# Sixty-four rows in the score and attention products of an audio tower, without the products of ones beside the later scores

## The chip, the cores and the metric

The kernel runs on the eight cores of one Trainium2 chip, two dies of four cores each. Every core takes four of the 32 batches and does the whole network on them with its own copy of the weights; the cores exchange nothing. The time is the device time of one launch in microseconds (us), which the slowest core sets.

## What is computed

Each batch is 375 rows of 128 numbers. The reference does, in this order:

```python
qkv = (x @ qkv_w + qkv_b)                    # 8 heads of 16
scores = q @ k.T * scale                     # per head, 375 x 375
M = max(scores, -1) - mean(scores, -1)
row_sel = the 93 rows of largest M per head
attn = softmax(where(row_sel, scores, -1e9)) # rows not chosen get the mean of v
x = layernorm(x + attn @ v @ out_w + out_b)
x = layernorm(x + gelu(x @ w1 + b1) @ w2 + b2)
x = layernorm(elu(maxpool(conv1d(x))))       # 375 rows become 188
h = x + distance_attention(layernorm(x))
h = h + mixture_of_8_experts(layernorm(h))   # best 2 of 8, 128 -> 512 -> 128
```

The output has 4 x 188 x 128 numbers a core.

## The kernel before, in words

Everything is written by hand with semaphores. Each engine has one program, and its order comes from a table of words (`ORDERS`, from line 71): a letter is a stage and a digit a batch or a group, and each time a word comes up, the next step of that stage is put on the engine. An engine works in that order and waits wherever a step's semaphore isn't there.

For the change the stages matter that make and use the **stacks**. Scores are wanted more exactly than one product of rounded numbers gives, so q and k of a head are each split into a rounded part and a remainder (`project`, lines 444 to 479). A product with a 0/1 matrix (`stack`, lines 482 to 497) then lays three copies of 16 rows on top of each other, 48 rows a head; two heads stand one above the other, head j from row 64j. ScalarE writes them to SBUF (line 828) and adds a bias that is 1 in row 48 of each half and 0 elsewhere. Rows 49 to 63 of a half are zero. Tiles of batches 0 and 1 are the first group's stacks, those of 2 and 3 the second's.

`scores` (lines 499 to 513) has 12 units a batch, each 125 query rows of two heads: two products over rows 0 to 47 of each half, one per PSUM bank, and then a maximum on VectorE (line 1065). Bank pairs alternate, so unit n waits for the maximum of unit n-2. `choose` takes two batches together: the maxima are turned by TensorE (line 522) and copied to rows (line 1073), and twelve rounds of "eight largest, then strike them out" on VectorE (lines 1078 and 1082) find the 93 chosen rows. The negated maxima go to DRAM and back (SyncE's DMAs, lines 420 and 425) into row 48 of the stacks of q. `attention` (lines 538 to 581) then does the products again over 49 rows (line 562), where row 48 of k holds ones and so adds the shift; ScalarE takes the exponential (line 854), and four heads at a time are multiplied with v (line 575). In the words of this text a score unit is s0 to s47 (s24 to s47 are those of batches 2 and 3), and an attention unit of a batch is T0 to T11.

`keep_warm` (line 436) is a product of ones, 128 rows by 376 columns of fp32, whose result nobody reads; it comes ahead of units that tables name: `WARM_UNITS` (line 60) for the scores, `WARM_ROUNDS` for the choice, `WARM_T` for the attention products. `set_lambda` (line 1155) is five tiny VectorE steps for the second attention; they stand where the first word `k0` stands in VectorE's table.

Of the kernel before, what the change touches and what calls it, by code (L numbers as in the profile page):

```python
# [7 lines left out]
ACT = mybir.ActivationFunctionType  # L8
AX = mybir.AxisListType
F32 = mybir.dt.float32  # L10
F32R = mybir.dt.float32r

NCORES = 8
BATCHES, N, C = 32, 375, 128
B = BATCHES // NCORES
G = 2
BG = B // G

H, DK = 8, 16
HP = H // 2  # L20
TOP = max(1, min(int(N * 0.25), N - 1))
ROUNDS = (TOP + 7) // 8
NE = N + 1
NT, TP = 3, 125
UNITS = HP * NT
# [13 lines left out]
K3 = 3 * DK  # L39
SHIFT = K3  # L40
HALF = 64
CHOICES = ((0, 2), (2, B))
CHOICE_OF = [k for k, (first, end) in enumerate(CHOICES) for _ in range(first, end)]
# [6 lines left out]
STACK_BANKS = (6, 7)  # L50
# [6 lines left out]
WARM_TURN = (0, 0, 0, 0)  # L57
WARM_V = (0, 0, 0, 0)
WARM_PAIR = ((), (), (), ())
WARM_UNITS = ((),(),(2,6,10),(2,6,10))  # L60
WARM_ROUNDS = ((1,3,5,7,9,11),())
WARM_T = ((0,4,8),(0,4,8),(),())

# [42 lines left out]
    "POOL":  # L106
# [4 lines left out]
    "DVE":  # L111
# [10 lines left out]
}  # L122


# [14 lines left out]

def shape_constants():  # L140

    k = np.zeros((128, 1), np.float32)
    k[[SHIFT, HALF + SHIFT]] = 1.0
    return k


def stacking():
# [11 lines left out]
def audio_tower(nc, a, out):  # L159
    with ExitStack() as ctx:  # L160
        def sb(name, shape, dt=F32):
            return ctx.enter_context(nc.sbuf_tensor(name, shape, dt))
# [6 lines left out]
        def sem(name):  # L169
            return ctx.enter_context(nc.semaphore(name))  # L170
# [12 lines left out]
        moeT = sb("moeT", [128, NB])  # L183
        gated = sb("gated", [128, NB])
        gateT = [sb(f"gateT{b}", [E, NB]) for b in range(B)]
        one_col = sb("ones_of_shifts", [128, 1])
        bv_col = sb("bv_col", [128, 1])
        bo_bc = sb("bo_bc", [128, C])
        wo = sb("wo", [128, C])
# [123 lines left out]
        s_lam_done = sem("s_lambda_scales")  # L313
        s_end = sem("s_zero_columns")
        s_one = sem("s_ones_of_shifts")
        s_xb = sem("s_output_bias_added")
        A = {n: sem("A_" + n) for n in
             "x_turned xT xneg xcT q_proj k_proj v_proj q_hi k_hi v q_rem k_rem q_lo k_lo pair stack scores maxed".split()}
# [59 lines left out]
        def _(sp):  # L378
# [1 line left out]
            sp.dma_start(early[:, 0:P_W], a["early"][:, 0:P_W]).then_inc(s_id, 16)  # L380
            sp.dma_start(early[:, P_W:], a["early"][:, P_W:]).then_inc(s_w0, 16)
            sp.dma_start(sel_f[:], a["stacking"]).then_inc(s_stk, 16)
            sp.dma_start(one_col[:], a["consts"]).then_inc(s_one, 16)
            for b in range(1, B):
                sp.dma_start(x[0:TP, b], xd[b]).then_inc(s_x[b], 16)
            for dst, src in const_loads:
# [29 lines left out]
            def choose(g):  # L416
                first, end = CHOICES[g]
                of_heads = shift_dram[g].rearrange("(b p j) n -> j b p n", b=end - first, p=HP)
                sp.wait_ge(T["negated"], g + 1)
                sp.dma_start(shift_dram[g], neg[0:H * (end - first)].bitcast(F32)).then_inc(T["shifts_stored"], 16)  # L420
                sp.wait_ge(T["shifts_stored"], 16 * (g + 1))
                sp.wait_ge(A["stack"], HP * end)
                for j in range(2):
                    row = HALF * j + SHIFT
                    sp.dma_start(stacks[g][row:row + 1, :, :, 0, 0:N].bitcast(F32), of_heads[j:j + 1]).then_inc(T["shifts"], 16)
                yield
# [5 lines left out]
        def _(pe):  # L432
# [66 lines left out]
            def scores(b):  # L499
                for unit in range(UNITS):  # L500
                    n = UNITS * b + unit
                    if n >= 2:
                        pe.wait_ge(A["maxed"], n - 1)
                    p, t = divmod(unit, NT)
                    pe.wait_ge(A["stack"], HP * b + p + 1)
                    if unit in WARM_UNITS[b]:
                        keep_warm(score_banks(n))
                    for j in range(2):
                        rows = slice(HALF * j, HALF * j + K3)
                        last = mm(ps[0:TP, score_banks(n) + j, 0:NE], stack_of(b, p, 0)[rows, TP * t:TP * t + TP],  # L510
                                  stack_of(b, p, 1)[rows, :], start=True, stop=True)
                    last.then_inc(A["scores"], 1)
                    yield
# [24 lines left out]
            def attention(b):  # L538
# [8 lines left out]
                def T_(u):  # L547
                    j, k = divmod(u, 2)
                    q, t = divmod(j, NT)
                    if u == 0:  # L550
                        pe.wait_ge(T["shifts"], 32 * (CHOICE_OF[b] + 1))
                        if b == 0:
                            pe.wait_ge(A["stack"], HP * B)
                    if u == 1 and b == BG:
                        pe.wait_ge(A["maxed"], UNITS * B)
                    if set_free(u):
                        pe.wait_ge(W["exp"], set_free(u))
                    if u in WARM_T[b]:
                        keep_warm(turned_banks(b, u))
                    for i in range(2):  # L560
                        rows = slice(HALF * i, HALF * i + SHIFT + 1)
                        last = mm(ps[0:TP, turned_banks(b, u) + i, 0:NE], stack_of(b, 2 * q + k, 1)[rows, TP * t:TP * t + TP],  # L562
                                  stack_of(b, 2 * q + k, 0)[rows, :], start=True, stop=True)
                    last.then_inc(W["st"], 1)
# [215 lines left out]
        def _(act):  # L780
# [40 lines left out]
                yield  # L821

            def stack(b):
                if b == 0:
                    act.wait_ge(s_one, 16)
                for p in range(HP):
                    act.wait_ge(A["pair"], HP * b + p + 1)
                    fn(stacks[b // BG][:, b % BG, p], ps[:, STACK_BANKS[0]:STACK_BANKS[1] + 1, 0:NE], ACT.Identity,  # L828
                       bias=one_col[:]).then_inc(A["stack"], 1)
                    yield  # L830

            def choose(g):
# [510 lines left out]
```

## Time and profile before

| | us |
|---|---|
| median of 3 runs | 270.69 (269.79 to 270.99) |
| the profiled execution | 270.68 |
| its span, core 0, the slowest | 268.8 |
| shortest span of a core (core 5) | 266.2 |

So 1.9 us of the profiled execution lie outside the span of its slowest core. Over that span TensorE is busy for 93%, VectorE for 63%, ScalarE for 61% and GpSimd for 12%. The page of the profile gives busy shares, the span in 40 slices and the chain of work that ended last; the trace behind it gives single instructions with their start, their length and what ended the idle time before them. A matmul of fp32 shows as two records, one of fp32r as one.

### The profile page before, as it was taken

To read this page: it belongs to the slowest core of one execution; us is meant where nothing else is said; L and a number is where in the kernel's file an instruction comes from. 1 tells how busy PE (TensorE), PEld (TensorE's weight loads), DVE (VectorE), ACT (ScalarE), POOL (GpSimd) and SP (SyncE) were. 2 spreads that over 40 slices of the span, in tenths; PEclk is the share of its full clock that TensorE was granted. 3 is DMA by queue.
4 is the path that set the end of the run, shared out by engine and by line. 5 is a ranking of instruction groups with operands and counts; after the bars stand their busy time and mean duration, and the time that the engine had idled before them with its cause. 6 is when DMAs were issued, how large, how long until landed. Compare 5 with 4: busy or idle time off the path is not lost.

```text
span 268.8 us, 4244 instructions; the slowest of 8 cores (266.2 to 268.8 us)
## 1 busy us (share of the span) xinstructions
PE 249.9 (93%) x1468; PEld 179.4 (67%) x1468; DVE 170.5 (63%) x516; ACT 162.9 (61%) x357; POOL 31.1 (12%) x57
## 2 busy tenths in 40 slices
PE   8799997989999688998999899999999999999991
PEld 4465765434444334434764697689899999999991
DVE  1278879998897997551687763658766554532331
ACT  2786675444456566596798468665665565556550
POOL 8140100001002001113022210202011001000000
PEclk9999999999999998899999999999999999999998
DMA  4459950000000000000000032000060005041000
GB/s 110 113 129 261 268 120 8 2 0 0 2 0 0 2 7 1 0 2 0 0 1 4 1 27 91 0 2 0 1 126 8 0 3 115 14 73 59 0 4 14
DMA packets 11037, 10.56 MB, mean 39 GB/s; under 512 B 3292, under 2 KB 7688, under 8 KB 11016
## 3 DMA queue, kind: packets, MB, share of 16 engines
q1 hardware_dynamic: 11016, 10.29, 15.8%
q8 instruction: 12, 0.20, 0.3%
q14 instruction: 9, 0.07, 0.1%
HBM read 9.83 MB, written 0.46 MB: 38 GB/s over the span
## 4 chain that ended last, share of the span: by engine, by line
PE 74%; DVE 14%; ACT 8%; issue 2%; POOL 0%; ACTq 0%; POOLq 0%
PE ps L751 15%; PE ps L737 15%; DVE choose_work L1082 5%; PE ps L510 5%; PE ps L439 4%; DVE top_v L1078 4%; PE ps L656 4%; PE ps L494 4%; ACT ex L854 3%; PE ps L575 3%; PE ps L635 3%; PE ps L562 3%; PE ps L639 3%; DVE maxes L1065 2%; PE ps L704 1%
## 5 line engine op out<-in xcount | busy, mean ns | idle before, releaser
L961 ACT ACTIVATE moe_hidden<-ps,mb 128x188 f32<-128x188 f32 x128 | 45.6, 413 | 27.4 <-PE ps L737 27.4
L737 PE MATMUL ps<-h2nT,mw 128*128 128x188 f32 x256 | 51.4, 324 | 0.0
L751 PE MATMUL ps<-moe_hidden,mw 128*128 128x188 f32 x256 | 51.0, 324 | 0.0
L1065 DVE TENSOR_REDUCE maxes<-ps 125x2 f32<-125x750 f32 x48 | 43.4, 934 | 11.8 <-PE ps L510 11.3
L854 ACT ACTIVATE ex<-ps 125x750 f32<-125x750 f32 x48 | 37.2, 799 | 20.9 <-PE ps L562 20.7
L737 PEld LDWEIGHTS ps<-h2nT,mw 128*128 128x128 f32 x256 | 42.2, 190 | 0.5
L751 PEld LDWEIGHTS ps<-moe_hidden,mw 128*128 128x128 f32 x256 | 41.9, 190 | 0.7 <-DVE moeT L1273 0.2
L1005 POOL TENSOR_TENSOR rstd<-veps,mhalf 94x2 f32<-94x2 f32 (+1 forms) x20 | 15.3, 769 | 134.7 <-DVE veps L1109 134.7
L1273 DVE SCALAR_TENSOR_TENSOR gated<-ps,mb,gate_bc 128x188 f32<-128x188 f32 x28 | 11.5, 411 | 19.7 <-PE ps L751 19.1
L439 PE MATMUL ps<-ones_f 128*128 128x376 f32 x44 | 21.1, 578 | 1.5 <-POOL ones_f L982 1.2
L575 PE MATMUL ps<-ex,v 125*32 125x375 f32 x192 | 19.8, 490 | 0.1
L891 ACT ACTIVATE hT<-ps,b 128x375 f32<-128x375 f32 x16 | 9.2, 573 | 12.6 <-PE ps L635 12.5
L635 PE MATMUL ps<-x1c,w 128*128 128x375 f32 x32 | 14.0, 518 | 2.9 <-ACT hT L891 2.8
L439 PEld LDWEIGHTS ps<-ones_f 128*128 128x128 f32 x44 | 8.2, 214 | 7.5 <-issue 4.2
L639 PE MATMUL ps<-hT,w 128*128 128x375 f32 x32 | 11.0, 484 | 1.3 <-ACT hT L891 1.3
L1078 DVE MAX8 top_v<-choose_work 16x8 f32<-16x375 f32 x22 | 11.8, 537 | 0.5
L1082 DVE MATCH_REPLACE8 choose_work<-top_v,choose_work 16x375 f32<-16x375 f32 x22 | 11.5, 521 | 0.0
L1277 DVE TENSOR_TENSOR moeT<-moeT,gated 128x188 f32<-128x188 f32 x28 | 9.9, 354 | 1.0
L562 PE MATMUL ps<-stacks_of_first_group 49*125 49x376 f32 x48 | 9.6, 397 | 0.8 <-ACT ex L854 0.5
L656 PE MATMUL ps<-hT,conv_w 128*128 128x375 f32 x24 | 10.1, 567 | 0.2 <-ACT hT L902 0.2
L828 ACT ACTIVATE stacks_of_first_group<-ps,ones_of_shifts 128x752 fp32r<-128x752 f32 x8 | 7.1, 885 | 5.0 <-PE ps L494 5.0
L510 PE MATMUL ps<-stacks_of_second_group 48*125 48x376 f32 x48 | 9.6, 403 | 0.5 <-DVE maxes L1065 0.5
(193 smaller groups left out, 376.4 us busy)
## 6 DMA issues: line engine op xcount, KB each, us to landing
mw<-in_W SPq DMA_DIRECT2D x1, 2048.0 KB, 11.0
gate_bc<-gate_scratch SPq DMA_DIRECT2D x4, 376.0 KB, 6.3
gate_bc<-gate_scratch SPq DMA_DIRECT2D x4, 282.0 KB, 5.8
x<-in_x SPq DMA_DIRECT2D x4, 187.5 KB
w<-in_ffn_w SPq DMA_DIRECT2D x2, 256.0 KB, 3.3
gate_bc<-gate_scratch SPq DMA_DIRECT2D x4, 94.0 KB, 4.7
out<-h SPq DMA_DIRECT2D x4, 94.0 KB
stacking_loaded<-in_stacking SPq DMA_DIRECT2D x1, 256.0 KB, 5.3
```

The source lines that it names most:

```text
L439: mm(ps[:, bank, 0:NE], ones_f[:, 0:128], ones_f[:], start=True, stop=True)
L510: last = mm(ps[0:TP, score_banks(n) + j, 0:NE], stack_of(b, p, 0)[rows, TP * t:TP * t + TP], stack_of(b, p, 1)[rows, :], start=True, stop= ...
L575: last = mm(ps[32 * i:32 * i + 32, 4, 0:N], v4[b][0:TP, t, QH * q + i, :], ex[0:TP, j % EX, i, 0:N], start=(t == 0), stop=(t == NT - 1))
L635: mm(ps[:, banks[f % len(banks)], 0:N], w1[:, 128 * f:128 * f + 128], x1T[w], start=True, stop=True).then_inc(W[f"f{f}"], 1)
L656: last = mm(ps[:, X, 0:N], cw[:, k, :], x2p[w][:, k:k + N], start=(k == 1), stop=(k == 2))
L737: last = mm(ps[:, ring_bank(done), NB * k:NB * k + NB], mw1[:, e, 128 * f:128 * f + 128], h2nT[b][:], start=True, stop=True)
L751: last = mm(ps[:, output_bank(b, e), 0:NB], mw2[:, e, f, :], mh[e % 2][:, f, :], start=(f == 0), stop=(f == NF - 1))
L854: fn(ex[0:TP, j % EX, 2 * k:2 * k + 2, 0:N], ps[0:TP, turned_banks(b, u):turned_banks(b, u) + 2, 0:N], ACT.Exp, scale=1.0 / float(np.sqrt( ...
L961: fn(mh[e % 2][:, f, :], ps[:, ring_bank(2 * done + half), NB * k:NB * k + NB], ACT.Relu, bias=mb1[:, NF * e + f:NF * e + f + 1]).then_inc ...
L1065: vv.tensor_reduce(maxes[0:TP, t, b, 2 * p:2 * p + 2], ps[0:TP, bank:bank + 2, 0:N], AX.X, ALU.max).then_inc(A["maxed"], 1)
L1078: single(vv.max(top_v[rows], src[rows]))
L1082: single(vv.match_replace(dst[rows], top_v[rows], src[rows], -BIG))
```

## The change

All products over a half of a stack, in `scores` and in `attention`, take 64 rows (lines 509 and 561 before). For this row 48 must be zero during the scores: ScalarE copies the stacks without a bias, and the ones of k's row 48 come later, by two DMAs a group from a rounded row of ones, after the last maximum of the group. The row is loaded as 1 x 375 instead of 128 x 1 and rounded by one ScalarE step. The six products of ones of `WARM_UNITS` are gone. The tables of VectorE and GpSimd are new; those of TensorE, ScalarE and SyncE are as they were.

```diff
-WARM_UNITS = ((),(),(2,6,10),(2,6,10))
+WARM_UNITS = ((),(),(),())
...
     "DVE":
-    "s0 s0 s0 k1 s0 s0 s0 s0 s0 s0 s0 s0 s0 s1 s1 s1 s1 s1 s1 s1 s1 s1 s1 s1 s1 k0 k0 k0 s2 c0 c0 c0 c0 c0 c0 c0 c0 "
+    "s0 s0 s0 s0 s0 s0 s0 s0 s0 s0 m0 s0 s0 s1 s1 s1 s1 s1 s1 k0 s1 s1 s1 k0 s1 s1 s1 s2 c0 c0 c0 c0 c0 c0 c0 c0 c0 "
...
-    k = np.zeros((128, 1), np.float32)
-    k[[SHIFT, HALF + SHIFT]] = 1.0
-    return k
+    return np.ones((1, N), np.float32)
...
-        one_col = sb("ones_of_shifts", [128, 1])
+        one_row = sb("ones_of_shifts", [1, N])
+        one_rounded = sb("rounded_ones_of_shifts", [1, N], F32R)
...
@@ SyncE, choose(g)
+                sp.wait_ge(A["maxed"], UNITS * end)
+                if g == 0:
+                    sp.wait_ge(s_one_r, 1)
+                for j in range(2):
+                    row = HALF * j + SHIFT
+                    sp.dma_start(stacks[g][row:row + 1, :, :, 1, 0:N].rearrange("o b p n -> o (b p) n").bitcast(F32),
+                                 one_rounded[:, None, :].to_broadcast([1, BG * HP, N]).bitcast(F32)).then_inc(T["shifts"], 16)
                 sp.wait_ge(T["negated"], g + 1)
                 sp.dma_start(shift_dram[g], neg[0:H * (end - first)].bitcast(F32)).then_inc(T["shifts_stored"], 16)
                 sp.wait_ge(T["shifts_stored"], 16 * (g + 1))
-                sp.wait_ge(A["stack"], HP * end)
...
@@ TensorE, scores(b)
-                        rows = slice(HALF * j, HALF * j + K3)
+                        rows = slice(HALF * j, HALF * j + HALF)
...
@@ TensorE, attention(b)
-                        pe.wait_ge(T["shifts"], 32 * (CHOICE_OF[b] + 1))
+                        pe.wait_ge(T["shifts"], 64 * (CHOICE_OF[b] + 1))
...
-                        rows = slice(HALF * i, HALF * i + SHIFT + 1)
+                        rows = slice(HALF * i, HALF * i + HALF)
...
@@ ScalarE, stack(b)
-                if b == 0:
+                if b == 1:
                     act.wait_ge(s_one, 16)
+                    fn(one_rounded[:], one_row[:], ACT.Copy).then_inc(s_one_r, 1)
                 for p in range(HP):
                     act.wait_ge(A["pair"], HP * b + p + 1)
-                    fn(stacks[b // BG][:, b % BG, p], ps[:, STACK_BANKS[0]:STACK_BANKS[1] + 1, 0:NE], ACT.Identity,
-                       bias=one_col[:]).then_inc(A["stack"], 1)
+                    fn(stacks[b // BG][:, b % BG, p], ps[:, STACK_BANKS[0]:STACK_BANKS[1] + 1, 0:NE], ACT.Copy).then_inc(A["stack"], 1)
```

On TensorE only the six products of ones go. Two of them stood here, before: score units are lines 510 and attention units lines 562, the turned values of a batch line 596, the output turn line 602.

```order
126 L510 MATMUL ps<-stacks_of_second_group 125x376 x2
127 L575 MATMUL ps<-ex,v 32x375 x8
128 L510 MATMUL ps<-stacks_of_second_group 125x376 x2
129 L596 MATMUL ps<-early,av_1 125x68 x3
130 L439 MATMUL ps<-ones_f 128x376
131 L562 MATMUL ps<-stacks_of_first_group 125x376 x2
132 L510 MATMUL ps<-stacks_of_second_group 125x376 x2
133 L439 MATMUL ps<-ones_f 128x376
134 L510 MATMUL ps<-stacks_of_second_group 125x376 x2
```

and now (each line number is six higher):

```order
121 L516 MATMUL ps<-stacks_of_second_group 125x376 x2
122 L581 MATMUL ps<-ex,v 32x375 x8
123 L516 MATMUL ps<-stacks_of_second_group 125x376 x2
124 L602 MATMUL ps<-early,av_1 125x68 x3
125 L445 MATMUL ps<-ones_f 128x376
126 L568 MATMUL ps<-stacks_of_first_group 125x376 x2
127 L516 MATMUL ps<-stacks_of_second_group 125x376 x4
```

The product of ones of the attention unit stays, that ahead of the score unit (s42 hereafter) is gone.

On VectorE, from the score maxima of the first two batches through the first choice, before:

```order
3 L1065 TENSOR_REDUCE maxes<-ps 125x2 x24
4 L1158 TENSOR_SCALAR lam<-lam 128x1
...
8 L1162 TENSOR_SCALAR lam<-lam 128x1
9 L1065 TENSOR_REDUCE maxes<-ps 125x2
10 L1073 COPY choose_rows<-ps 16x375
...
27 L1065 TENSOR_REDUCE maxes<-ps 125x2 x2
...
30 L1065 TENSOR_REDUCE maxes<-ps 125x2
...
33 L1065 TENSOR_REDUCE maxes<-ps 125x2
...
36 L1065 TENSOR_REDUCE maxes<-ps 125x2 x4
```

and now:

```order
3 L1071 TENSOR_REDUCE maxes<-ps 125x2 x18
4 L1164 TENSOR_SCALAR lam<-lam 128x1
...
8 L1168 TENSOR_SCALAR lam<-lam 128x1
9 L1071 TENSOR_REDUCE maxes<-ps 125x2 x7
10 L1079 COPY choose_rows<-ps 16x375
...
27 L1071 TENSOR_REDUCE maxes<-ps 125x2 x2
...
34 L1071 TENSOR_REDUCE maxes<-ps 125x2 x6
```

The five steps of lambda move from behind the maximum of s23 to behind that of s17, and two maxima (s27 and s28) move from between the ninth, tenth and eleventh rounds to behind the eleventh. Further on, some pieces of the later batches' layernorms and of the experts' sums trade places with a neighbour.

On SyncE the two DMAs of ones of each group stand ahead of the store of the negated maxima:

```order
27 L424 DMA stacks_of_first_group<-rounded_ones_of_shifts 1x8x375 x2
28 L427 DMA shift_scratch<-negated_rows 16x375
29 L431 DMA stacks_of_first_group<-shift_scratch 1x8x375 x2
30 L424 DMA stacks_of_second_group<-rounded_ones_of_shifts 1x8x375 x2
31 L427 DMA shift_scratch<-negated_rows 16x375
32 L431 DMA stacks_of_second_group<-shift_scratch 1x8x375 x2
```

Before, rows 27 and 30 were not there.

## Rows read from the trace of the kernel before

**Rows 1.** The page: busy time of each engine.

```profile
PE 249.9 (93%) x1468; PEld 179.4 (67%) x1468; DVE 170.5 (63%) x516; ACT 162.9 (61%) x357; POOL 31.1 (12%) x57
```

**Rows 2.** Core 0 in three stretches: from:to length, busy by engine, granted clock.

```profile
59.70:85.60 25.90, 24.91 (x162) 11.61 (x163) 22.03 (x42) 12.74 (x19) 2.52 (x3) 1.00 0.00 1
85.60:102.70 17.10, 13.62 (x74) 5.90 (x72) 15.69 (x46) 10.43 (x17) 0.85 (x1) 1.00 0.02 4
38.80:59.70 20.90, 17.99 (x83) 9.46 (x84) 19.92 (x47) 10.64 (x15) 0.00 (x0) 1.00 0.02 3
```

**Rows 3.** The chain that ended last: start, length, what.

```profile
63.57 0.83 PE ps L439 x2
...
81.53 0.83 PE ps L439 x2
...
105.70 3.81 PE ps L656 x6
...
172.49 2.52 PE ps L639 x8
...
189.86 1.89 PE ps L656 x6
```

**Rows 4.** TensorE in order of time: score unit s31, with its wait in brackets.

```profile
59.70 0.43 PE L510 MATMUL ps<-stacks_of_second_group 48*125 48x376 f32 x2 [0.54 <-DVE maxes L1065]
```

**Rows 5.** Groups of 59.7 to 85.6: count, busy, mean ns, idle before and its releaser.

```profile
L1065 DVE TENSOR_REDUCE maxes<-ps 125x2 f32<-125x750 f32 x18 | 16.4, 934 | 2.6 <-PE ps L510 2.4
L854 ACT ACTIVATE ex<-ps 125x750 f32<-125x750 f32 x14 | 11.1, 795 | 11.8 <-PE ps L562 11.7
```

**Rows 6.** VectorE in order of time: maxima, lambda, maxima s37 to s40, both choices' first copies.

```profile
30.39 3.48 DVE L1065 TENSOR_REDUCE maxes<-ps 125x2 f32<-125x750 f32 x4 [0.50 <-PE ps L510]
...
39.80 0.15 DVE L1158 TENSOR_SCALAR lam<-lam 128x1 f32<-128x1 f32 x1
...
41.48 0.53 DVE L1073 COPY choose_rows<-ps 16x375 f32<-16x375 f32 x1
...
69.09 0.94 DVE L1065 TENSOR_REDUCE maxes<-ps 125x2 f32<-125x750 f32 x1 [0.37 <-PE ps L510]
...
71.08 2.63 DVE L1065 TENSOR_REDUCE maxes<-ps 125x2 f32<-125x750 f32 x3
...
86.08 0.54 DVE L1073 COPY choose_rows<-ps 16x375 f32<-16x375 f32 x1 [1.05 <-PE ps L522]
```

**Rows 7.** TensorE in order of time, score units s19 and s20, and the first turn of maxima.

```profile
34.13 0.61 PE L510 MATMUL ps<-stacks_of_first_group 48*125 48x376 f32 x4
...
40.95 0.48 PE L522 MATMUL ps<-early,maxes 125*16 125x125 f32 x3
```

**Rows 8.** Groups over the span: products over 48 and over 49 rows.

```profile
L510 PE MATMUL ps<-stacks_of_second_group 48*125 48x376 f32 x48 | 9.6, 403 | 0.5 <-DVE maxes L1065 0.5
L562 PE MATMUL ps<-stacks_of_second_group 49*125 49x376 f32 x48 | 8.8, 409 | 0.2 <-ACT ex L854 0.2
```

**Rows 9.** SyncE's DMA issues of the first choice, in order of time.

```profile
42.58 0.35 SPq L420 DMA_DIRECT2D shift_scratch<-negated_rows  x1
44.11 1.41 SPq L425 DMA_DIRECT2D stacks_of_first_group<-shift_scratch  x2
```

**Rows 10.** Windows of cores 0 and 3 around their lower clock; columns as in rows 2.

```profile
102.40:105.80 3.40, 2.60 (x19) 1.77 (x17) 3.17 (x12) 2.28 (x6) 0.14 (x1) 0.98 0.01 2
105.80:109.20 3.40, 3.40 (x6) 1.96 (x7) 0.30 (x1) 1.74 (x3) 0.00 (x0) 0.52 0.00 0
...
96.80:100.20 3.40, 2.24 (x21) 0.99 (x23) 3.19 (x14) 1.68 (x3) 0.00 (x0) 1.00 0.04 7
100.20:103.60 3.40, 3.32 (x17) 1.75 (x18) 2.37 (x9) 1.28 (x2) 0.85 (x1) 0.50 0.01 2
```

**Rows 11.** Spans and mean granted clock of cores 0 and 1.

```profile
core 0: 268.8 us, clock 0.989
core 1: 267.6 us, clock 0.998
```

More of the change, by code:

```diff
@@ L315, in audio_tower @@
         s_one = sem("s_ones_of_shifts")
+        s_one_r = sem("s_rounded_ones")
         s_xb = sem("s_output_bias_added")
@@ L382, in _ @@
             sp.dma_start(sel_f[:], a["stacking"]).then_inc(s_stk, 16)
-            sp.dma_start(one_col[:], a["consts"]).then_inc(s_one, 16)
+            sp.dma_start(one_row[:], a["consts"]).then_inc(s_one, 16)
             for b in range(1, B):
```

24 rows, old and new, of the table ORDERS are left out of this document.

## The prediction

> **What bounds the kernel now.** First the busy shares [rows 1]: TensorE is busy for 93% of the span, but a share over the whole span hides where it waits. So next the chain that ended last, in order of time, and then the engines' busy times in the stretches between which that chain changes hands [rows 2]. From 38.8 to 59.7 us it is VectorE's: 19.92 of 20.9 us busy with the first choice and a few maxima; TensorE has 2.9 us to spare. From 59.7 to 85.6 it is TensorE's, 24.91 of 25.9 us busy with the scores of batches 2 and 3 and the attention of batches 0 and 1. VectorE is busy for 22.03 us there, so it is close behind. From 85.6 to 102.7 it is VectorE's again, the second choice. Behind that the chain stays with TensorE, with short steps of the others, to the end.
>
> Of the six removed products of ones the chain holds four, 0.83 us each, the first at 63.57 and the last at 81.53 [rows 3]. The other two, ahead of s26 and s30, stand in VectorE's stretch; at its end TensorE even waits 0.54 us for a maximum before s31 [rows 4].
>
> The clock: every core of this run has the full 2.4 GHz level nearly throughout. Cores 0 and 3 fall to 1.2 GHz once, core 3 for longer. Core 0 does so at 105.8 us [rows 10], in the first convolution, which takes 3.81 us on the chain where the same work takes 1.89 later [rows 3]. Ahead of a fall TensorE was not idle: 2.60 of 3.40 us on core 0 and 2.24 of 3.40 on core 3 [rows 10], and what it did there was attention units, products with v, small products and turns by the identity. Cores 0 and 1 differ by 1.2 us of span [rows 11], core 1 having no fall; so I price one fall at 1.2 us, with 1.9, the convolution's loss, as its other end.
>
> **The change part by part.**
>
> *Four products off TensorE's chain.* 4 x 0.83 = 3.3 us go from TensorE's stretch. It doesn't all arrive at the second choice, since two others come to the fore. VectorE's 18 maxima there waited for TensorE for 2.6 us in all [rows 5]; that is all they can come forward by. Step by step: without the product before s34, all of TensorE's order behind it is about 0.8 earlier. Without the one before s38, 1.6, but from 69.09 to 73.71 VectorE works without a pause (a maximum, four steps of batch 0's division, three maxima [rows 6]), and s39 and s40 need banks that these maxima free; the maxima are only some 0.75 earlier, s40 and the first attention unit of batch 1 1.1. Without the product before s42, 1.5 rather than 1.9, because attention units of batches 0 and 1 share a pair of banks and each waits for the exponential before it, 795 ns [rows 5]. Without the one before s46, about 2.0, at T5 of batch 1 and at s47. The last maximum and the turn of the maxima follow. Term: -2.0 us; its ends are 0 (VectorE takes it all) and -3.3.
>
> The Trainium skill says that changing the tiling mode of the array, not just the tile, drains it (TensorEngine Tiling (Array Packing), Key Properties); a full-height product between two half-height ones would pay that twice. The trace has a product of ones at 0.83 us on the chain, and 2.52 us for four fp32 products of 375 columns in a row, 0.63 each [rows 3]. With the excess of 0.20 left behind the term before VectorE's share would be 4 x 0.63 = 2.5 us rather than 3.3.
>
> *Two products off VectorE's stretch.* 0: the choice rounds hide them, and VectorE's order decides when s31 can run.
>
> *Maxima s27 and s28 behind the eleventh round.* VectorE's sum up to the maximum of s29 is the same. But s29 and s30 now wait for these maxima, so they run just ahead of their own, at about 58.0 and 59.0 us. s31 still waits for the maximum of s29, which ends where it did. 0.1 us at most; I take 0.
>
> *Lambda's five steps moved.* Each takes 0.15 us, with gaps some 0.85 together from 39.80 on, and one maximum more follows. But the copy of the choice's rows at 41.48 also waits for TensorE's turn of the maxima, done at 40.95 + 0.48 = 41.43 [rows 6, 7]. So their going brings 0.1. In their new place, after the maximum of s17, they push that of s18 by some 0.9, from an end at 33.87 (30.39 + 3.48) to 34.8 [rows 6]. TensorE's s20, at about 34.4 now, needs it, since s18 and s20 share banks [rows 7]. That is 0.4 later on TensorE's own chain, with no pause to absorb it, and the choice starts 0.4 later less the 0.1. Term: +0.4; ends +0.8 (the whole of the five steps) and -0.1.
>
> *64 rows.* A product over 49 rows takes 409 ns, one over 48 rows 403 [rows 8]. Both lie in a half of the array and both stream 376 columns; I take 0 for 64 rows. Ends: 0 to +6 ns for each of the 96 pairs, 0.6 us, with the difference of those rows taken at its worst.
>
> *Stacks copied without bias, the row of ones rounded, two DMAs a group.* ScalarE saves some tens of ns on each of 16 copies, which TensorE's chain doesn't see: 0, with 0.3 gained as an end. The rounding is one small step in a ScalarE pause. SyncE is free from the maximum of s23, done when lambda's steps begin at 39.80 [rows 6], until the negated maxima at 42.58 [rows 9]. Two DMA issues of the same shape took 1.41 us, so the new ones are out by 41.3, and nothing queued behind them is late: 0. In the second group ScalarE's negation, which the store waits for, stands behind more work, so there is more room. If the ones landed late instead, the first attention unit would be late, with VectorE's rounds as cover.
>
> *Later exchanges on VectorE.* They lie where TensorE sets the pace; 0, within 0.3 either way.
>
> **Sum.** -2.0 + 0.4 = -1.6 us against the profiled execution, 270.68, which is the median of the runs (270.69). That gives **269.1 us**, with falls of the clock as before.
>
> **The rivals.**
>
> *A. 64 rows keep the clock up, everywhere.* If the chip takes a half filled to 64 rows for more work than one filled to 48 or 49, the falls behind the second choice go too, since attention units are part of what ran ahead of them. For it: TensorE was busy and the clock still fell [rows 10], so being busy isn't all that counts. Against it: only a few attention units lie in such a stretch. Time: 269.1 - 1.2 = 267.9.
>
> *C. One more fall on the slowest core.* With the products of ones gone, TensorE has some 7 us of scores, attention units and products with v with none between them, from T8 of batch 0 to T0 of batch 1, and behind that scores, units and turns. That resembles what ran ahead of the falls, only closer packed. One fall costs 1.2: 270.3.
>
> *D. The clock stays low among the scores.* The same mechanism, but the level doesn't come back before the second choice. In 59.7 to 85.6 TensorE has 1 us idle [rows 2], so nothing hides it. A fall as long as core 0's, 3.4 us [rows 10], loses at most 1.7 there; it decides from the second fall on: 269.1 + 2 x 1.7 = 272.5. With the level low for all of the stretch's 22.6 us it would lose up to 11, some 280. For it: no row shows the stretch without them, and the falls [rows 10] came after stretches without them. Against: TensorE is nearly without a pause in it.
>
> The Trainium skill has it that activity releases the clock, and that a turn by the identity doesn't count as busy in the same way (TensorE: Matmul & The Clock Gate, Parts 1 and 4). The trace agrees in so far as turns ran ahead of both falls, and it would point to C or D where turns and half-height products stand without products of ones: 270.3 or 272.5 instead of 269.1.
>
> *E. VectorE takes all of it.* The first term is 0: 271.1, the same as now within the noise. Against: 2.6 us of its waits ended with TensorE [rows 5].
>
> **How the numbers follow.** The forecast (call it B) 0.38, A 0.28, C 0.18, D 0.10, E 0.06. The likeliest is B, 269.1, whose own range with its ends is 268.3 to 270.0. The range of 8 in 10 leaves out D and the lower tip of A: 267.5 to 271.2. A measurement of this kernel can tell about 0.5%, 1.35 us, from no change: faster is below 269.3, slower above 272.0. Faster: 0.27 of A, 0.26 of B, 0.03 of C: 0.56. Slower: D's 0.08 and little else: 0.09. Same: 0.35.
>
> **What would show it.** In the changed profile: the second choice's copy of rows (86.08 now on core 0 [rows 6]) at 84.5; the first choice's copy (41.48) at 41.8; VectorE's idle time before maxima in the score stretch well below 2.6 us; products over 64 rows at 400 to 410 ns; the DMAs of ones issued and gone before the store. A is shown by a granted clock of 1.00 on all cores, C or D by 0.50 somewhere between 60 and 86 us. The prediction is wrong if the second choice starts no earlier at an undisturbed clock, or if the time goes above 272.

## The result, and the profile after

| | before | after |
|---|---|---|
| median of 6 runs each on one chip, us | 270.64 (269.12 to 270.99) | 274.53 (271.06 to 279.87) |
| the profiled execution, us | 270.68 | 271.06 |
| its span, core 0, the slowest, us | 268.8 | 269.0 |

The change makes the kernel slower, by 1.4% in the medians; the ratio is 1.0112 with a 95% interval of 1.0066 to 1.0157. Ratios here leave out runs that lie more than 1.5% above the fastest of their kernel or in which one die was over 1% slower than the other, and the counts of cores below leave out the eight runs of 293 us and more, in which two or more neighbouring cores lost over 20 us; where a kernel's own falls of the clock reach that far, the median over all runs, shown beside, is the better guide. A **fall** is a stretch in which a core's TensorE is granted 1.2 instead of 2.4 GHz. The profiled execution is the fastest of the six. Page, busy times and granted clock, which answer to [rows 1]:

```profile
PE 246.4 (92%) x1456; PEld 177.0 (66%) x1456; DVE 170.6 (63%) x516; ACT 162.0 (60%) x358; POOL 31.1 (12%) x57
...
PEclk9999999986999999999999999999999999999998
```

TensorE has 3.5 us less to do, and the clock has a dent in slices 9 and 10 (6.7 us each, so about 54 to 67 us) that the forecast didn't have. The spans and clocks of the cores, with [rows 11]:

```profile
core 0: 269.0 us, clock 0.984
core 1: 267.7 us, clock 0.988
core 2: 266.2 us, clock 0.995
core 3: 267.6 us, clock 0.997
core 4: 268.6 us, clock 0.987
```

Cores 0, 1, 4 and 7 fall to 1.2 GHz, beginning between 58.8 and 60.4 us, three of them for 3.4 us and core 0 for 6.8. Windows of core 0, which fell, and of core 2, which didn't (columns as in [rows 2]):

```profile
56.00:58.00 2.00, 1.24 (x6) 0.37 (x4) 1.97 (x4) 0.80 (x1) 0.00 (x0) 1.00 0.00 0
58.00:60.00 2.00, 1.74 (x10) 0.77 (x14) 2.00 (x3) 0.80 (x1) 0.00 (x0) 0.71 0.00 0
60.00:62.00 2.00, 2.00 (x13) 0.69 (x6) 0.61 (x2) 0.33 (x1) 0.00 (x0) 0.50 0.00 0
62.00:64.00 2.00, 2.00 (x6) 0.79 (x6) 1.91 (x5) 0.46 (x1) 0.00 (x0) 0.50 0.00 0
64.00:66.00 2.00, 2.00 (x14) 0.38 (x10) 1.24 (x3) 0.98 (x2) 0.00 (x0) 0.58 0.00 0
...
56.00:58.00 2.00, 1.28 (x6) 0.37 (x4) 1.97 (x4) 0.80 (x1) 0.00 (x0) 1.00 0.00 0
58.00:60.00 2.00, 1.69 (x14) 0.63 (x14) 2.00 (x4) 0.80 (x1) 0.00 (x0) 1.00 0.00 0
```

Both cores did the same work at the same pace up to 58 us; one fell, the other not. VectorE is busy without a pause there, and TensorE waits for it, unit by unit. TensorE of core 0 in order of time:

```profile
56.37 0.43 PE L568 MATMUL ps<-stacks_of_first_group 64*125 64x376 f32 x2
57.18 0.44 PE L516 MATMUL ps<-stacks_of_second_group 64*125 64x376 f32 x2 [0.38 <-DVE maxes L1071]
58.02 0.44 PE L516 MATMUL ps<-stacks_of_second_group 64*125 64x376 f32 x2 [0.41 <-DVE maxes L1071]
58.30 0.33 PE L568 MATMUL ps<-stacks_of_first_group 64*125 64x376 f32 x2
58.87 0.68 PE L516 MATMUL ps<-stacks_of_second_group 64*125 64x376 f32 x2 [0.24 <-DVE maxes L1071]
```

These are s29, s30 and s31. The product of ones ahead of s30, which is gone, stood in just these pauses. On the undisturbed core 2 the two first copies of the choices, as in [rows 6]:

```profile
40.69 0.54 DVE L1079 COPY choose_rows<-ps 16x375 f32<-16x375 f32 x1 [0.26 <-PE ps L528]
...
84.31 0.54 DVE L1079 COPY choose_rows<-ps 16x375 f32<-16x375 f32 x1 [0.95 <-PE ps L528]
```

From copy to copy it takes 43.62 us there, on all four cores without a fall 43.6; before it was 86.08 - 41.48 = 44.60, and 44.57 to 44.60 on all eight cores. So the stretch gained 1.0 us. A core with a short fall has 45.0 (cores 1, 4, 7), core 0 with the longer one 46.45. In the other five runs the lowest mean clock of a core was 0.969 to 0.941, against 0.984 in this one: longer falls than this profile shows.

Why 1.0 and not 2.0: groups between 59.7 and 85.6 of core 2, with [rows 5], and the attention units of core 1 before, which had no fall:

```profile
L1071 DVE TENSOR_REDUCE maxes<-ps 125x2 f32<-125x750 f32 x18 | 16.2, 931 | 2.0 <-PE ps L516 1.8
...
L568 PE MATMUL ps<-stacks_of_first_group 64*125 64x376 f32 x28 | 5.7, 407 | 2.5 <-ACT ex L860 2.5
```

```profile
L562 PE MATMUL ps<-stacks_of_first_group 49*125 49x376 f32 x28 | 5.5, 387 | 0.5 <-ACT ex L854 0.5
```

TensorE's wait for the exponentials went from 0.5 to 2.5 us. VectorE's waits for TensorE only went from 2.6 to 2.0. The two cores reach this stretch up to 1 us apart, but from the first copy to the second the waits for the exponentials are the same 0.5 and 2.5.

Last, behind the second choice, VectorE of core 2:

```profile
223.55 0.41 DVE L1279 SCALAR_TENSOR_TENSOR moeT<-ps,mb,gate_bc 128x188 f32<-128x188 f32 x1 [3.52 <-DMA gate_bc<-gate_scratch]
...
225.51 0.59 DVE L1120 TENSOR_SCALAR xn<-h,mv,rstd 94x128 f32<-94x128 f32 x2
```

The new table puts the end of batch 3's last layernorm (225.51) behind the first weighed sums of batch 2's experts, which wait 3.52 us for a DMA of their weights. TensorE then waits for the layernorm's output, for 0.2 to 0.7 us on seven of the eight cores; in the profiles of e1 and e11 below, where the layernorm stands ahead, the same product waits on no core. TensorE of core 2:

```profile
226.15 0.38 PE L717 MATMUL ps<-early,xn 94*128 94x94 f32 x2 [0.59 <-DVE xn L1120]
```

### The profile page after: what moved, and what is told of

It reads as the page before. It is cut to its first block, busy times and chain, and to the rows that moved or that the text cites. A ratio compares the mean times of both kernels' runs of the same rounds, so it can differ in the third digit from the quotient of the medians.

```text
span 269.0 us, 4222 instructions; the slowest of 8 cores (266.2 to 269.0 us)
## 1 busy us (share of the span) xinstructions
PE 246.4 (92%) x1456; PEld 177.0 (66%) x1456; DVE 170.6 (63%) x516; ACT 162.0 (60%) x358; POOL 31.1 (12%) x57
## 4 chain that ended last, share of the span: by engine, by line
PE 69%; DVE 15%; ACT 9%; DMA 3%; issue 2%; POOL 0%; SPq 0%; ACTq 0%; POOLq 0%
PE ps L757 14%; PE ps L743 13%; DVE choose_work L1088 5%; DVE top_v L1084 4%; ACT ex L860 4%; PE ps L516 4%; PE ps L581 4%; PE ps L568 3%; PE ps L500 3%; PE ps L445 3%; PE ps L662 3%; PE ps L641 3%; DVE maxes L1071 3%; PE ps L645 3%; DMA gate_bc<-gate_scratch 2%
## 5 line engine op out<-in xcount | busy, mean ns | idle before, releaser
L581 PE MATMUL ps<-ex,v 125*32 125x375 f32 x192 | 21.1, 518 | 0.1
L445 PE MATMUL ps<-ones_f 128*128 128x376 f32 x32 | 15.4, 585 | 2.1 <-POOL ones_f L988 1.2
L568 PE MATMUL ps<-stacks_of_first_group 64*125 64x376 f32 x48 | 10.3, 426 | 2.8 <-ACT ex L860 2.5
L568 PEld LDWEIGHTS ps<-stacks_of_first_group 64*125 64x125 f32 x48 | 4.7, 191 | 11.3 <-ACT ex L860 6.6
L516 PE MATMUL ps<-stacks_of_second_group 64*125 64x376 f32 x48 | 9.9, 422 | 1.3 <-DVE maxes L1071 1.3
L445 PEld LDWEIGHTS ps<-ones_f 128*128 128x128 f32 x32 | 6.2, 222 | 6.4 <-issue 3.2
L516 PEld LDWEIGHTS ps<-stacks_of_second_group 64*125 64x125 f32 x48 | 4.8, 196 | 7.8 <-DVE maxes L1071 5.8
```

The lines of the kernel that those rows point to most:

```text
L445: mm(ps[:, bank, 0:NE], ones_f[:, 0:128], ones_f[:], start=True, stop=True)
L581: last = mm(ps[32 * i:32 * i + 32, 4, 0:N], v4[b][0:TP, t, QH * q + i, :], ex[0:TP, j % EX, i, 0:N], start=(t == 0), stop=(t == NT - 1))
```

## The experiments

Three things changed: the rows (with the DMAs of ones that they need), the products of ones, and the tables of VectorE and GpSimd, which go together here. All experiments, each beside the kernel before on the same chip; "low cores" counts those whose mean clock over a run was below 0.975, in the runs under 293 us (one fall of 3.4 us costs about 0.006, so these spent at least some 12 us at the lower level).

| run | rows | products of ones | table | median us | ratio (95%) | low cores |
|---|---|---|---|---|---|---|
| after | 64 | none | new | 274.53 | 1.0112 (1.0066 to 1.0157) | 7 of 48 |
| e1 | 64 | none | old | 270.87 | 1.0011 (0.9981 to 1.0042) | 4 of 88 |
| e2 | 64 | six | new | 271.63 | 1.0032 (1.002 to 1.0043) | 0 of 88 |
| e3 | 48 | none | old | 280.57 | 1.037 (1.0343 to 1.0396) | 23 of 48 |
| e4 | 48 | six | new | 271.99 | 1.0053 (1.0033 to 1.0073) | 0 of 48 |
| e5 | 64 | six | old | 270.50 | 0.998 (0.9966 to 0.9993) | 0 of 96 |
| e6 | 64 | s30 | new | 271.20 | 1.0029 (1.0013 to 1.0046) | 0 of 72 |
| e9 | 48 | none | new | 282.20 | 1.0434 (1.0408 to 1.0459) | 33 of 56 |
| **e10** | 64 | s30 | old | **268.67** | 0.9919 (0.9906 to 0.9931) | 0 of 40 |
| e14 | 48 | s30 | old | 269.10 | 0.995 (0.9933 to 0.9967) | 0 of 40 |
| e11 | 64 | none | new, rear back | 274.08 | 1.0062 (1.0022 to 1.0103) | 12 of 96 |
| e12 | 64 | none | new, front back | 272.99 | 1.0019 (0.9987 to 1.0051) | 8 of 96 |
| e13 | 64 | none | new, both back | 270.04 | 0.9979 (0.9955 to 1.0004) | 4 of 96 |
| e15 | 64 in scores | none | old | 280.19 | 1.0312 (1.0266 to 1.0358) | 13 of 48 |
| e16 | 64 in attention | none | old | 279.62 | 1.03 (1.025 to 1.035) | 33 of 64 |
| e17 | 64 | s26 | old | 277.14 | too few alike | 6 of 32 |
| e18 | 64 | s30, half height | old | 268.66 | 0.9924 (0.9903 to 0.9945) | 0 of 32 |

In the rows "48" the attention goes over 49, as before.

**Each part undone.** First the tables of VectorE and GpSimd, put back to those of before, the rest as after.

```diff
-    "s0 s0 s0 s0 s0 s0 s0 s0 s0 s0 m0 s0 s0 s1 s1 s1 s1 s1 s1 k0 s1 s1 s1 k0 s1 s1 s1 s2 c0 c0 c0 c0 c0 c0 c0 c0 c0 "
+    "s0 s0 s0 k1 s0 s0 s0 s0 s0 s0 s0 s0 s0 s1 s1 s1 s1 s1 s1 s1 s1 s1 s1 s1 s1 k0 k0 k0 s2 c0 c0 c0 c0 c0 c0 c0 c0 "
...
```

> The changed kernel (64 rows, no products of ones among the scores) with the tables of VectorE and GpSimd of the kernel before. Theory 1 (the new VectorE table makes s29 to s31 wait for maxima, and there TensorE has too little to do for the clock; the missing products alone are harmless): no core at the lower level between 56 and 86 us, the slowest core some 2 us shorter than before, 268.5 to 269.5 us. Theory 2 (the missing products of ones are the cause, wherever the maxima stand): falls between 56 and 86 us on some cores as in the changed kernel, 271 to 276 us with runs far apart.

With the old tables the time is 270.87 instead of 274.53. That isn't all the tables' own cost, since e2 takes off nearly as much in another way: it is 1.8 us of waits (below), and the rest goes with a low core in 4 of 11 runs instead of 5 of 6. Falls at 58 to 61 us stayed, short ones in the profile (cores 3, 6 and 7).

The change with its products of ones put back:

```diff
-WARM_UNITS = ((),(),(),())
+WARM_UNITS = ((),(),(2,6,10),(2,6,10))
```

> The changed kernel with its six products of ones among the scores put back (64 rows, new tables). Theory 1: the product ahead of s30 stands just where the clock fell, so it helps, but s29 to s31 still wait; 270 to 271.5 us. Theory 2: no fall between 56 and 86 us on any core, 270 to 271 us. If 64 rows count for more than 48, the falls at 100 to 109 us of the kernel before are missing here too, and the time is 269.3 to 270.

No core of 88 is low any more. The falls at 59 us come from the missing products, and 1.1 us over e5 (271.63 against 270.50, on two chips) is left for the new table.

The kernel before, with nothing done but the six products taken out:

```diff
-WARM_UNITS = ((),(),(2,6,10),(2,6,10))
+WARM_UNITS = ((),(),(),())
```

> The kernel before without its six products of ones among the scores, all else kept (48 and 49 rows, old tables). If the filled rows don't matter for the clock: the same time and the same falls as the 64-row kernel with old tables that is sent with it. If they matter: more cores at the lower level between 56 and 86 us and a longer time than that kernel, 273 us or more, and falls at 100 to 109 us besides.

10 us slower than before: over 48 and 49 rows a fall that begins at 59 or 60 us can stay, and each of the six runs has a low core. Windows of core 4, span 278.6 us:

```profile
57.50:60.00 2.50, 1.44 (x12) 0.52 (x12) 2.47 (x4) 1.06 (x2) 0.00 (x0) 0.98 0.00 0
60.00:75.00 15.00, 14.36 (x59) 6.88 (x57) 8.21 (x15) 4.68 (x7) 0.84 (x1) 0.50 0.00 0
75.00:91.00 16.00, 15.58 (x67) 7.53 (x65) 9.48 (x21) 5.04 (x7) 1.32 (x2) 0.51 0.00 1
91.00:93.00 2.00, 1.39 (x12) 0.74 (x16) 1.42 (x4) 1.01 (x2) 0.36 (x1) 1.00 0.00 0
```

TensorE is busy for 29.94 of the 31 us from 60 to 91, and keeps the level of 1.2 GHz all the while.

Only the new tables, and only the rows (e4 is before with the tables of after, e5 is e1 with `WARM_UNITS` as before):

> The kernel before with the new tables of VectorE and GpSimd, all else kept (48 and 49 rows, products of ones in). Theory 1 in its strong form (the table alone brings the fall at 59 us): falls between 56 and 66 us on some cores, over 271.5 us. Theory 2: none there, since the product of ones ahead of s30 stands in that place; 270 to 271 us, as before.

> The changed kernel with the old tables and the six products of ones: against the kernel before only the rows (and the DMAs of ones) change. If a half filled to 64 rows counts for more than one of 48 or 49, the falls at 100 to 109 us get rarer: 269.3 to 270.2 us, cores without a fall at 267 us as before. If it doesn't: 270.7, with as many falls as before.

The tables alone cost 1.3 us. The rows alone gain 0.2%. A product's length stayed (402 ns over 64 rows in the second group's scores on core 2, and 402 over 48), but short falls got rarer: a mean clock below 0.992 shows on 14 of 96 cores, and in all runs of the kernel before, beside these experiments, on 224 of 656.

**Which product.** The one ahead of s30 alone, on 64 rows with the old tables, then the same on 48 rows, and with the new tables:

```diff
-WARM_UNITS = ((),(),(),())
+WARM_UNITS = ((),(),(6,),())
```

> 64 rows, old tables, and of the six products of ones only that ahead of s30, which VectorE's rounds hide. If the fall at 59 us comes from the stretch around s30 being thin, it goes with this one product, while the gain of the other five stays: spans of 265.3 us on cores without a fall, 269.3 us, runs close together. If TensorE's later stretch (66 to 80 us) is also too thin, falls come there instead, 271 us or more in some runs.

> The kernel before (48 and 49 rows, old tables) with only the product of ones ahead of s30: the best 64-row kernel but for the rows. If the rows decide how the clock takes the score stretch without products of ones: falls between 66 and 86 us on some cores, 271.5 us or more. If the product ahead of s30 is all that matters and the rows don't: 268.5 to 269.5 us, as with 64 rows.

> The changed kernel with the one product of ones ahead of s30 put back, new tables kept. If the lack of that product makes the falls: no fall at 59 us on any core, and the time is the 268.7 us of the same kernel with old tables plus what the new tables cost, 1.0 to 1.8 us: 269.7 to 270.5 us, runs close together. If the waits of s29 to s31 make them with or without it: 272 us or more.

e10 is the fastest version but for e18, which equals it: 2.0 us better than before, 5.9 better than after. While TensorE has work its profile has no fall; on some cores the level drops at about 262 us, behind TensorE's last product, where it costs nothing. Copy to copy takes 43.6 us on all eight cores. Short falls are rarer too: 2 of 40 cores have a mean clock below 0.992, in e1 43 of 88. Core 0, where TensorE now has work at 56 to 58 us:

```profile
56.00:58.00 2.00, 1.88 (x11) 0.86 (x8) 1.94 (x4) 0.64 (x2) 0.00 (x0) 1.00 0.00 0
58.00:60.00 2.00, 1.47 (x8) 0.50 (x7) 1.93 (x5) 1.26 (x2) 0.00 (x0) 1.00 0.00 0
```

e14 against e10 prices the rows with that product in place: 0.4 us, with 18 of 40 cores below 0.992 against 2 of 40. The profile of e14 has no fall at 59 us, but short ones at 98 to 108 us (cores 1, 2 and 7) and at 76 to 79 us, among the scores (cores 4 and 6). So on 48 rows the other products of ones may have had a small use too. In e6 the same product costs time. TensorE of core 0:

```profile
58.57 0.44 PE L516 MATMUL ps<-stacks_of_second_group 64*125 64x376 f32 x2 [0.37 <-DVE maxes L1071]
59.42 0.90 PE L445 MATMUL ps<-ones_f 128*128 128x376 f32 x2 [0.41 <-DVE maxes L1071]
```

With maxima s27 and s28 behind the eleventh round, s30's bank comes free only then, and the product of ones stands behind that wait: copy to copy 44.0 us instead of 43.6 on all eight cores. e2 and e4 show it too, 44.9 against 44.6.

The counterpart of e3 with the new tables, 48 rows:

> 48 and 49 rows, no products of ones among the scores, new tables: the changed kernel but for its rows. If 64 rows are what keeps the falls at 59 us short: long falls as in the same kernel with old tables (280.6), 280 to 283 us, against the 274.5 of the changed kernel. If the new tables' waits matter more than rows: about the changed kernel's time.

282.20, another 1.6 us, and falls of up to 31 us, the first from 59 us on.

**The new table in pieces.** e11 is after with the last layernorm of batch 3 moved back ahead of the first weighed sums; e12 is after with the front moved back (lambda behind s23, maxima s27 and s28 between the rounds); e13 has both.

```diff
-    ... m2 g2 m2 m2 m2 m2 m2 m2 g2 m2 k3 m2 ...
+    ... m2 g2 m2 m2 k3 m2 m2 m2 m2 g2 m2 ...
```

```diff
-    ... s1 s1 s1 s1 s1 s1 k0 s1 s1 s1 k0 s1 s1 s1 s2 c0 c0 c0 c0 c0 c0 c0 c0 c0 s2 s2 k0 c0 k1 c0 c0 s2 ...
+    ... s1 s1 s1 s1 s1 s1 s1 s1 s1 s1 s1 s1 k0 k0 s2 c0 c0 c0 c0 c0 c0 c0 c0 c0 s2 s2 k0 c0 s2 k1 c0 s2 c0 s2 ...
```

> The changed kernel with one step of its VectorE table moved: the last layernorm of batch 3 stands ahead of the experts' first weighing of batch 2 again, as before. If that order is what cost the later part, every core without a fall is 0.9 us shorter (266.2 rather than 267.1 us); the falls at 59 us are untouched, so the median stays over 272 us. If the later loss has another cause, spans are as in the changed kernel.

> The changed kernel with the front of its VectorE table as before (lambda behind s23, the maxima of s27 and s28 between the rounds), the rest of the table new. If the front makes the falls at 59 us longer and more frequent, the share of cores with a long fall (mean clock under 0.975) drops from 7 of 48 towards the 4 of 88 of the old tables, and the median is 0.9 us over theirs, 271.8. If the falls come from the missing products alone, the share stays at about one in seven and the median at 273 to 275 us.

> The changed kernel with both parts of its VectorE table moved back (front: lambda and the maxima of s27 and s28; rear: the last layernorm of batch 3). Each alone took 0.5 us off the span of a core without a fall (267.1 to 266.6). If these two are the whole cost of the new tables, such a core is at 265.3 to 266.1 us, as with the old tables; if another exchange costs too, it stays at 266.4 or more. Falls at 59 us stay, so the median is that of the 64-row kernel with old tables or above, 270.9 to 273 us.

On cores whose clock was at least 0.998 the median span was 267.1 us after, 266.6 in e11 and in e12, 265.7 in e13, and 265.3 in e1. So each piece costs 0.5 us and both 1.4, most of the tables' 1.8. These medians are over 8 to 32 cores, on more than one chip, and that of the kernel before, 267.0 in all, is 266.8 to 267.2 from one set of runs to the next: the pieces are known to some 0.3 us. The rear in e1, core 2, with the layernorm ahead of the wait:

```profile
220.87 0.60 DVE L1120 TENSOR_SCALAR xn<-h,mv,rstd 94x128 f32<-94x128 f32 x2 [0.81 <-POOL rstd L1011]
222.22 0.41 DVE L1279 SCALAR_TENSOR_TENSOR moeT<-ps,mb,gate_bc 128x188 f32<-128x188 f32 x1 [0.75 <-DMA gate_bc<-gate_scratch]
```

The front shows in the first choice's copy: 41.55 us is its mean over the 48 cores of the profiles with the new front, 40.93 over the 96 with the old one (standard errors 0.06 and 0.05). The medians of the runs are no measure of these pieces, since long falls come and go in them; e12 still has falls on five cores.

**What keeps or ends a fall.** Only one of the two kinds of product over 64 rows, then another product of ones, then one of half height:

```diff
-                        rows = slice(HALF * i, HALF * i + HALF)
+                        rows = slice(HALF * i, HALF * i + SHIFT + 1)
```

> The run without products of ones and with the old tables, but the attention products over 49 rows again; only the scores go over 64. With 64 rows in both that run had a median of 270.9, with 48 and 49 rows 280.6. If the scores' rows are what shortens a fall that began at 59 us: 270 to 273. If the attention products' rows are: 278 to 281. If each half of them does half: 274 to 277.

```diff
-                        rows = slice(HALF * j, HALF * j + HALF)
+                        rows = slice(HALF * j, HALF * j + K3)
```

> The counterpart: 64 rows in the attention products alone, 48 in the scores, no products of ones, old tables. If the attention products' rows count: 270 to 273. If the scores' rows do: 278 to 281. Both stand in about equal numbers in the stretch from 59.7 to 85.6 us, so I expect something between for both, 273 to 277.

My guess of something between was wrong: both stay near 280. Core 7 of e16 and core 3 of e15 stay at 0.50 from 60 to 90 us. With either kind over fewer rows every run has a low core, 14 of 14; with both over 64 it is 4 of 11 (e1). So the rows decide how often a fall grows long. They don't rule it out: with 64 rows in both kinds core 3 of e11 stays at 0.50 from 60 to 90 us as well, and other cores of e15 and e16 have falls of only 3 to 7 us.

```diff
-WARM_UNITS = ((),(),(6,),())
+WARM_UNITS = ((),(),(2,),())
```

> As the best version so far (64 rows, old tables, one product of ones), but the one product ahead of s26 in place of that ahead of s30. If any product of ones in VectorE's stretch is enough: 268.7, no fall at 59 us. If the place matters, right ahead of where the falls began: as without any, 270 to 273, with falls at 59 us on two to four cores.

The place matters: as thin as without (1.43 and 1.39 us busy of 2.00 from 56 to 58 and 58 to 60 on core 2), and falls on five cores, up to 28 us long, on 64 rows. At 277.14 it is above the range I gave; four runs between 269.27 and 278.56 don't show that it is worse than e1.

```diff
-            def keep_warm(bank, n=1):
+            def keep_warm(bank, n=1, rows=128):
...
-                    mm(ps[:, bank, 0:NE], ones_f[:, 0:128], ones_f[:], start=True, stop=True)
+                    mm(ps[:, bank, 0:NE], ones_f[0:rows, 0:128], ones_f[0:rows, :], start=True, stop=True)
...
-                        keep_warm(score_banks(n))
+                        keep_warm(score_banks(n), rows=HALF)
```

> As the best version so far, but the product of ones ahead of s30 over 64 rows in place of 128: it takes the same time on TensorE, so the thin stretch is filled as before. If only TensorE's idle time matters for the falls at 59 us: 268.7 and no fall there, as with the full product. If a half-height product counts for less, as the stacks over 48 rows seem to: falls at 59 us on some cores and 270 to 273.

268.66, and no fall on any core while TensorE has work. What the product does is fill the pause; its full height isn't needed.

## Why the prediction was wrong

The forecast was 269.1 us with a range of 267.5 to 271.2; the measured median is 274.53. Most of the 5.4 us between them is the clock, the rest waits. On cores without a fall, which had 267.0 us before, the forecast stands for 265.4, and the change has 267.1: 1.7 us of waits. Of these, 1.0 is what the four products on the chain brought less than forecast, 0.5 the exchanges in the rear and 0.2 what lambda's steps cost beyond their 0.4. The other 3.7 are falls. With 1.9 us outside the span, the median run's slowest core takes 272.6 us, 5.5 above a core without a fall; before it took 268.7, 1.7 above.

**The step that failed** is "Two products off VectorE's stretch: 0, the choice rounds hide them". Their own time is hidden, as it says. But I costed only that time. The one ahead of s30 filled a stretch where TensorE has 1.2 to 1.3 us of work in 2, and held the clock. With it alone put back (e10, e14, e6) no core of 152 was low; with only the other hidden one (e17) 6 of 32 were. Over the table, none of the 52 runs with a product ahead of s30 has a low core, and 58 of the 84 without it do. The kernel before, which has it too, has low cores in 2 of 82 runs, of 284 us both. The removal of the four products on the chain, at which the rivals C and D looked, is harmless on 64 rows as long as that one stands: e10 lacks them all. Whether they could do its work without it, no run shows.

**Rival D** (the clock stays low among the scores, 272.5, up to 280) is what happened, more or less, in five of the six runs, at 0.10 the second least likely. The profiled one, 271.06 us with short falls, is nearer to C (one more fall, 270.3). D's price per fall holds: 1.7 us at most for 3.4, and 1.4 was measured (45.0 against 43.6 us); C's 1.2 was a little low. Its place doesn't: I looked from 60 us on, where TensorE has no pauses, and took "nearly without a pause" as speaking against it. The falls begin one stretch earlier, in VectorE's, and then run into TensorE's, where every microsecond counts. Nor does a stretch without pauses end them, as e3 showed.

The Trainium skill has it that activity releases the clock (TensorE: Matmul & The Clock Gate, Part 1). The trace agrees for the start in so far as the falls came behind the waits of s29 to s31, though cores with the same waits didn't fall. It disagrees for the end: 29.94 of 31 us busy in e3, and the level stayed at 1.2 GHz. The page's remark on turns (Part 4), which led me to C and D, is not what decided: no turn by the identity stands between 56 and 59 us.

**Four products off the chain**, -2.0: -1.0 measured, from 44.6 to 43.6 us, on every undisturbed core. I let TensorE's waits for ScalarE's exponentials take 0.4 of 3.3, at s42 alone; they took 2.0. The waits fit a loop through one pair of banks, product, exponential, next product, in which a product of ones that is taken out only lengthens the wait; that loop is my reading, the 2.0 us are measured.

**Lambda's steps**, +0.4: 41.55 - 40.93 = +0.6 at the first choice's copy, within the ends. **Maxima s27 and s28**, 0: right as the change has it (after and e1 both have 43.62), and wrong as soon as a product of ones stands ahead of s30 (+0.4 in e6).

**Later exchanges on VectorE**, 0 within 0.3: missed. They cost 0.5 us by e11 alone and 0.9 with the front moved back (266.6 in e12 against 265.7 in e13). I had argued that they lie where TensorE sets the pace. But VectorE works in order, and a layernorm queued behind a sum that waits for a DMA waits with it; TensorE then lacks the layernorm's output (0.59 us of wait on core 2).

**64 rows**, 0 for their own time: right. **Rival A** (they keep the clock up, 267.9 with the falls behind the second choice gone) is half right. These falls got rarer (e5, e14 against e10), worth some 0.4 us, not 1.2; but one is left in e5's profile, on core 6 at 104 to 109 us. The prediction's count of such falls was also short: core 6 of the kernel before has one as well, at 106 to 109 us, beside cores 0 and 3. That the rows decide how often a fall among the scores grows long, 270.9 against 280.6 us, no rival had. **The DMAs of ones**, 0: they were issued at 38.97 for 1.48 us, the store at 41.76, as forecast. **Rival E** (VectorE takes all) is out.

Of the step by the Trainium skill's rule on tiling modes (TensorEngine Tiling (Array Packing), Key Properties), e18 says more. From the product of ones to the next attention unit behind s30 it is 58.83 - 57.73 = 1.10 us on core 0 in e10, and 57.97 - 57.09 = 0.88 with half height. The 0.22 are near the excess of 0.20 that the prediction worked out for a full-height product between half-height ones, but they don't show that it is the drain: in e18 the half-height product of ones (57.09) and a product of s30 (57.10) start side by side, which in e10 they don't. The time lies in VectorE's shadow there.

**Not settled**: why it takes 64 rows in both kinds to make long falls rarer; what ends a long fall at about 91 us; why one core falls and another with the same windows doesn't; which of the waits of s29 to s31 is the one too many. The new front adds to them. On 64 rows without the products low cores are more frequent with it, 19 of 144 (after, e11) against 16 of 280 (e1, e12, e13), or 13 of 18 runs against 15 of 35, which is not far from chance. The old front has falls too.

## What to carry to other kernels

A product that nobody reads can have a price of 0 on the chain of waits and still be worth more than what it costs: before it is taken out, look at how busy TensorE is right around it without it, in stretches of 2 us as here, and keep the one in the thinnest place. Try without the others, and look at several runs, since one profile can show only the mildest of them. When a stretch changes hands, ask for every product whether it is the third engine (here ScalarE's exponentials) that gets its time, and in a table that is worked in order keep what others wait for ahead of anything that waits for a DMA.

## What the runs showed of the hardware that I had not expected

- A core can stay at 1.2 GHz for 31 us with TensorE 97% busy, in products over 48 or 49 of 64 rows of a half, in products with v and a few products of ones (e3, core 4).
- With 64 rows in both kinds of product and no products of ones 4 of 88 cores are low, at 270.9 us (e1); with 64 in only one kind it is 13 of 48 and 33 of 64, at 280.2 and 279.6 us (e15, e16). Falls of about 30 us occur with either (e11, e15).
- One product of ones of 0.8 us, in a pause of TensorE, decides between 2 of 40 and 43 of 88 cores with a mean clock below 0.992 (e10, e1), and on 48 rows between low cores on 0 of 40 and 23 of 48 (e14, e3). Of half height it does the same.
- With a full-height product of ones between half-height products the next unit started 0.22 us later than with one of half height, which ran beside a score product (e10, e18).
